# Attention and FFN on one core: operand addresses in SBUF, and who transposes attention's output

### What does this kernel compute?

```python
x = hidden_states                      # (1, 2048, 512), f32
xn = layernorm(x)
# gated delta-rule attention: 8 key heads, 16 value heads of 128
q, k, v = split(silu(causal_conv(xn @ W_qkv)))
z = xn @ W_z
o = recurrent_scan(l2norm(q), l2norm(k), v, g, beta)     # state 128 x 128 per head
og = rmsnorm(o) * norm_weight * silu(z)                  # (2048, 16 * 128)
s = og @ W_out                                           # (2048, 512)
# FFN: 2 experts of 8, chosen from the logits summed over all tokens
h = gelu(xn @ w1[sel] + b1[sel])                         # 2 x (2048, 2048)
y = sum_k rw[:, k] * (h @ w2[sel] + b2[sel])             # (2048, 512)
out = x + s * silu(y)
```

### What was edited?

It has two parts. The tiles that TensorE reads on the left side of SBUF are put at addresses that have one remainder mod 512 bytes: the small tiles (`cvx`, `norms`, `roots`, `c_neg`, `nw`) are moved between them, and a tile `gap` of 224 bytes is added. And TensorE's transposes of `og` in the last stage are taken out. During FFN parts 1 to 13, 64 times, a 512 x 128 piece of `og` is loaded in four transfers that put each 32 x 32 block at its transposed place, VectorE transposes within the 32 x 32 blocks, and the result is stored to a new DRAM tensor `ogT_dram`; the last stage loads its tiles from there, and ScalarE and VectorE make the high and low parts from SBUF instead of PSUM.

```diff
-        for k in ("k", "q"):
-            cvx[k] = alloc(att, f"cvx_{k}", [SB + KW - 1])
         w_hi["v0"], w_lo["v0"] = (alloc(att, f"w_{n}_v0", [ND, P], f32r) for n in ("hi", "lo"))
         E = alloc(att, "E", [CPS, REP * P])
         w_hi["v1"], w_lo["v1"] = (alloc(att, f"w_{n}_v1", [ND, P], f32r) for n in ("hi", "lo"))
         w_hi["z"], w_lo["z"] = (alloc(att, f"w_{n}_z", [ND, REP * HD], f32r) for n in ("hi", "lo"))
-        for k in ("v0", "v1"):
+        for k in ORDER:
             cvx[k] = alloc(att, f"cvx_{k}", [SB + KW - 1])
+        norms = alloc(att, "norms", [4, 2 * CPS])
+        roots = alloc(att, "roots", [4, 2 * CPS])
+        c_neg = alloc(att, "c_neg", [4, CPS, REP])
...
         taps = alloc(att, "taps", [4 * KEY_HEADS, KW])
+        kqT = alloc(att, "kqT", [KQ_LIFE, CPS, 2, P])
+        CP = alloc(att, "CP", [5, NCH, P])
         powers = alloc(att, "powers", [2 * CPS])
...
         p2 = ExitStack()
-        kqT = alloc(p2, "kqT", [KQ_LIFE, CPS, 2, P])
-        CP = alloc(p2, "CP", [5, NCH, P])
-        norms = alloc(p2, "norms", [4, 2 * CPS])
         inv_n = alloc(p2, "inv_n", [CPS])
-        roots = alloc(p2, "roots", [4, 2 * CPS])
-        c_neg = alloc(p2, "c_neg", [4, CPS, REP])
...
         prod = alloc(p2b, "prod", [VM, B32])
+        alloc(p2b, "gap", [56])
         VT = alloc(p2b, "VT", [2, NCH, P])
...
+        swap = ExitStack()
+        og_x = alloc(swap, "og_x", [2, 4 * P])
+        og_y = alloc(swap, "og_y", [2, 4 * P])
+        swap.close()
         og_in = [alloc(top, "og_in0", [HEADS * HD])]
-        nw = alloc(top, "nw", [1])
         fw.update({(n, h, 1): alloc(top, f"ffn_w{n}_{h}1", [ND * FW], f32r) for n in (1, 2) for h in ("hi", "lo")})
         th3 = alloc(top, "th3", [D])
+        nw = alloc(top, "nw", [1])
...
+        def swaps(n):
+            return range(max(SWAPS * (n - 1), 0), min(SWAPS * n, NSWAP))
...
# TensorE
-            def turn_og(t):
-                for m in range(4):
-                    i = 4 * t + m
-                    if m == 0:
-                        pe.wait_ge(S_[f"og_in{t % OG_BUFS}"], 16 * (t // OG_BUFS + 1))
-                    if i >= 4:
-                        pe.wait_ge(S_["ogT_lo"], i - 3)
-                    else:
-                        pe.wait_ge(S_["gelu"], NBLK * NF - 3 + m)
-                    for h in range(4):
-                        r = pe.transpose(bank[m][:, h * P:(h + 1) * P], og_in[t % OG_BUFS][:, (4 * m + h) * P:(4 * m + h + 1) * P], C["ident"])
-                    r.then_inc(S_["turned"], 1)
...
-                else:
-                    turn_og(0)
                 down(j)
             for t in range(NT):
-                if t + 1 < NT:
-                    turn_og(t + 1)
                 finish(t)
...
# ScalarE (VectorE's low part likewise)
-                    act.copy(ogT_hi[:, tb, 4 * m:4 * m + 4, :], bank[m][:, :].rearrange("p (h t) -> p h t", h=4)).then_inc(S_["ogT_hi"], 1)
+                    act.copy(ogT_hi[:, tb, 4 * m:4 * m + 4, :], og_part(t, m)).then_inc(S_["ogT_hi"], 1)
...
# VectorE
+            def swap_og(u):
+                dve.wait_ge(S_[f"og_raw{u % 2}"], 64 * (u // 2 + 1))
+                if u >= 2:
+                    dve.wait_ge(S_[f"og_turned{u % 2}"], 16 * (u // 2))
+                dve.transpose(og_y[:, u % 2, :], og_x[:, u % 2, :]).then_inc(S_["og_swap"], 1)
...
                 down(j)
+                if n:
+                    for u in swaps(n):
+                        if u % SWAPS == sb or (u % SWAPS == NSB and sb == NSB - 1):
+                            swap_og(u)
...
# SyncE
+            def load_swap(u):
+                t0, e = u // HEADS * SB, u % HEADS
+                if u >= 2:
+                    sp.wait_ge(S_["og_swap"], u - 1)
+                for q in range(NQD):
+                    at = e * P + q * B32
+                    src = og_dram[t0:t0 + SB, at:at + B32].rearrange("(b i) j -> i b j", i=B32)
+                    dst = og_x[q * B32:(q + 1) * B32, u % 2, :].rearrange("p (b j) -> p b j", j=B32)
+                    sp.dma_start(dst, src).then_inc(S_[f"og_raw{u % 2}"], 16)
+
+            def store_swap(u):
+                sp.wait_ge(S_["og_swap"], u + 1)
+                t, e = u // HEADS * CPS, u % HEADS
+                dst = ogT_dram[t:t + CPS, :, e, :].rearrange("t p c -> p t c")
+                sp.dma_start(dst, og_y[:, u % 2, :].rearrange("p (t c) -> p t c", t=CPS)).then_inc(S_[f"og_turned{u % 2}"], 16)
...
+            load_swap(0)
+            load_swap(1)
             for n in range(1, len(FPARTS)):
                 load_ffn(n, 1, index)
+                for u in swaps(n - 2):
+                    if u % SWAPS == 0:
+                        store_swap(u)
+                        if u + 2 < NSWAP:
+                            load_swap(u + 2)
                 load_ffn(n, 2, index)
                 if n == 2:
                     load_out(0)
-                    load_og(0)
...
+                for u in swaps(n - 2):
+                    if u % SWAPS:
+                        store_swap(u)
+                        if u + 2 < NSWAP:
+                            load_swap(u + 2)
+            load_og(0)
             load_out(3)
```

More of the change, by code:

```diff
@@ L44 @@
 OG_BUFS = 3
+NSWAP = NSB * HEADS
+SWAPS = 5
 def constants():
@@ L72 @@
 x0 x1 x2 x3 x4 x5 x6 x7 constants constants1 small_weights gate_in w_raw0 w_raw1 og_out0 og_out1
-ffn_bias ffn_bias1 ffn_raw0 ffn_raw1 wo_raw og_in0 og_in1 og_in2 x_res0 x_res1 out0 out1
+ffn_bias ffn_bias1 ffn_raw0 ffn_raw1 wo_raw og_raw0 og_raw1 og_turned0 og_turned1 og_in0 og_in1 og_in2 x_res0 x_res1 out0 out1
 rows_out eg0 eg1 dec0 dec1 begin0 begin1 a_out a_in v_out vt_in
@@ L82 @@
 up_hi gelu ffn_hi gate_tanh wo_hi ogT_hi
-h_lo acc0 acc gate wo_scaled ogT_lo gated
+h_lo acc0 acc gate wo_scaled ogT_lo gated og_swap
 ffn_lo wo_lo out_sum
-up down turned s_sum
+up down s_sum
 """.split()
@@ L104, in build @@
         a_dram = nc.dram_tensor("a_dram", (2, NPROB, B32, B32), f32, kind="Internal").ap()
+        ogT_dram = nc.dram_tensor("ogT_dram", (NT, P, HEADS, P), f32, kind="Internal").ap()
         v_dram = nc.dram_tensor("v_dram", (2, NPROB, B32, B32), f32, kind="Internal").ap()
@@ L252, in fw_rows, with og_part @@
             return fw[m, part, n % 2][:, :].rearrange("p (k n) -> p k n", k=ND if m == 1 else NF)
+        def swaps(n):
+            return range(max(SWAPS * (n - 1), 0), min(SWAPS * n, NSWAP))
+        def og_part(t, m):
+            return og_in[t % OG_BUFS][:, 4 * m * P:4 * (m + 1) * P].rearrange("p (h t) -> p h t", h=4)
         def bc_heads(v):
@@ L1127, in turned_og @@
                 for m in range(4):
-                    act.wait_ge(S_["turned"], 4 * t + m + 1)
+                    if m == 0:
+                        act.wait_ge(S_[f"og_in{t % OG_BUFS}"], 16 * (t // OG_BUFS + 1))
                     if t >= 2 and m == 0:
                         act.wait_ge(S_["s_sum"], t - 1)
-                    act.copy(ogT_hi[:, tb, 4 * m:4 * m + 4, :], bank[m][:, :].rearrange("p (h t) -> p h t", h=4)).then_inc(S_["ogT_hi"], 1)
+                    act.copy(ogT_hi[:, tb, 4 * m:4 * m + 4, :], og_part(t, m)).then_inc(S_["ogT_hi"], 1)
             act.wait_ge(S_["small_weights"], 16)
@@ L1596, in turned_og @@
                     dve.wait_ge(S_["ogT_hi"], 4 * t + m + 1)
-                    dve.tensor_tensor(ogT_lo[:, tb, hs, :], bank[m][:, :].rearrange("p (h t) -> p h t", h=4), ogT_hi[:, tb, hs, :].bitcast(f32), SUB).then_inc(S_["ogT_lo"], 1)
+                    dve.tensor_tensor(ogT_lo[:, tb, hs, :], og_part(t, m), ogT_hi[:, tb, hs, :].bitcast(f32), SUB).then_inc(S_["ogT_lo"], 1)
+            def swap_og(u):
[3 more added lines that the diff above has]
+                dve.transpose(og_y[:, u % 2, :], og_x[:, u % 2, :]).then_inc(S_["og_swap"], 1)
             def finish(t):
@@ L1990, in load_out @@
                 sp.dma_start(wo_raw[:, :, :], w_out[hs.start * HD:hs.stop * HD, :].rearrange("(a p) n -> p a n", p=P)).then_inc(S_["wo_raw"], 16)
+            def load_swap(u):
[12 more added lines that the diff above has]
+                sp.dma_start(dst, og_y[:, u % 2, :].rearrange("p (t c) -> p t c", t=CPS)).then_inc(S_[f"og_turned{u % 2}"], 16)
             def load_og(t):
                 if t >= OG_BUFS:
-                    sp.wait_ge(S_["turned"], 4 * (t - OG_BUFS + 1))
+                    sp.wait_ge(S_["ogT_lo"], 4 * (t - OG_BUFS + 1))
                 elif t:
                     sp.wait_ge(S_["up"], NBLK * NF)
-                sp.dma_start(og_in[t % OG_BUFS][:, :], og_dram[t * P:(t + 1) * P, :]).then_inc(S_[f"og_in{t % OG_BUFS}"], 16)
+                else:
+                    sp.wait_ge(S_["og_turned0"], 16 * (NSWAP // 2))
+                    sp.wait_ge(S_["og_turned1"], 16 * (NSWAP // 2))
+                    sp.wait_ge(S_["og_swap"], NSWAP)
+                sp.dma_start(og_in[t % OG_BUFS][:, :], ogT_dram[t, :, :, :].rearrange("p e c -> p (e c)")).then_inc(S_[f"og_in{t % OG_BUFS}"], 16)
             def load_x(t):
```

### Where does the old version spend its time?

One profiled execution on the slowest core, in us unless ns is written; L12 is line 12 of the kernel. 1 busy time (PEld: TensorE's weight loads), 2 busy tenths in 40 slices (PEclk: granted clock), 3 DMA queues, 4 the chain that ended last, 5 costly groups with the idle time before them and its releaser, 6 DMA issues.

```text
span 2125.1 us, 39639 instructions
## 1 busy us (share of the span) xinstructions
PE 2046.0 (96%) x13986; PEld 1737.0 (82%) x13986; DVE 1297.4 (61%) x3105; ACT 907.5 (43%) x2525; POOL 826.1 (39%) x2123
## 2 busy tenths in 40 slices
PE   5689999999999999999999999999999999999999
PEld 3578888888888888888888778888888888887887
DVE  6768887778778887878776354444444443364222
ACT  4456555455555565555655432222222322232111
POOL 2356666565666666666657210011001110010001
PEclk8889999999999999999999999999999999999999
DMA  4233544444535435343443220000000111022331
GB/s 130 40 74 76 96 87 99 74 97 81 90 90 94 93 81 98 81 103 81 98 78 86 70 80 20 21 31 21 30 20 21 40 31 49 0 89 91 119 119 60
DMA packets 219060, 150.68 MB, mean 71 GB/s; under 512 B 113264, under 2 KB 200176, under 8 KB 216816
## 3 DMA queue, kind: packets, MB, share of 16 engines
q1 hardware_dynamic: 185680, 144.15, 29.0%
q10 hardware_dynamic: 33184, 4.01, 1.2%
HBM read 118.48 MB, written 29.62 MB: 70 GB/s over the span
## 4 chain that ended last, share of the span: by engine, by line
PE 68%; issue 12%; DVE 6%; DMA 5%; POOL 4%; ACT 3%; SPq 2%; ACTq 0%; POOLq 0%; DVEq 0%
PE bank L317 17%; PE bank L319 16%; PE bank L318 16%; DMA VT<-v_dram 4%; PE bank L549 2%; PE bank L558 2%; PE bank L532 2%; PE bank L452 2%; PE bank L540 2%; PE bank L568 2%; PE bank L511 1%; POOL V L1760 1%; PE bank L517 1%; POOL prod L1758 1%; POOL y_out L1809 1%
## 5 line engine op out<-in xcount | busy, mean ns | idle before, releaser
L1758 POOL TENSOR_TENSOR prod<-A_in,V 128x60 f32<-128x60 f32 (+24 forms) x992 | 301.0, 303 | 273.3 <-DMA A_in<-a_dram 203.0
L1760 POOL TENSOR_TENSOR V<-V,prod 128x60 f32<-128x60 f32 (+24 forms) x992 | 310.9, 313 | 77.7
L1097 ACT ACTIVATE hid<-bank,bias 128x512 f32<-128x512 f32 x128 | 88.2, 689 | 458.0 <-PE bank L319 458.0
L1562 DVE TENSOR_TENSOR h_lo<-hid,h_hi 128x512 fp32r<-128x512 f32 x128 | 89.9, 704 | 314.3 <-ACT h_hi L1104 314.1
L1799 POOL TENSOR_TENSOR ffn_w_lo<-ffn_raw,ffn_w_hi 128x1024 fp32r<-128x1024 f32 x32 | 77.7, 2429 | 479.5 <-ACT ffn_w_hi L1087 479.5
L1576 DVE SCALAR_TENSOR_TENSOR gate_acc<-bank,rw,gate_acc 128x512 f32<-128x512 f32 x240 | 177.8, 748 | 63.0 <-PE bank L319 61.3
L317 PE MATMUL bank<-ffn_w_hi,h_hi 128*128 128x512 f32 x512 | 201.0, 393 | 2.7 <-DVE gate_acc L1571 1.6
L317 PE MATMUL bank<-xn_hi,ffn_w_hi 128*128 128x512 f32 x512 | 202.1, 395 | 0.0
L319 PE MATMUL bank<-xn_hi,ffn_w_lo 128*128 128x512 f32 x512 | 201.1, 393 | 0.0
L319 PE MATMUL bank<-ffn_w_hi,h_lo 128*128 128x512 f32 x512 | 200.9, 392 | 0.0
L318 PE MATMUL bank<-xn_lo,ffn_w_hi 128*128 128x512 f32 x512 | 200.9, 392 | 0.0
(11 more groups left out here) (225 smaller groups left out, 5167.1 us busy)
## 6 DMA issues: line engine op xcount, KB each, us to landing
E<-eg_dram SPq DMA_DIRECT2D x64, 256.0 KB, 7.8
A_in<-a_dram SPq DMA_DIRECT2D x32, 512.0 KB, 4.0
decb<-dec_dram SPq DMA_DIRECT2D x128, 128.0 KB, 4.0
og_dram<-og SPq DMA_DIRECT2D x64, 256.0 KB, 2.1
ffn_raw<-w SPq DMA_DIRECT2D x32, 512.0 KB, 3.6
og_in<-og_dram SPq DMA_DIRECT2D x16, 1024.0 KB, 5.3
w_raw<-group_w SPq DMA_DIRECT2D x48, 256.0 KB, 7.6
x_in<-x SPq DMA_DIRECT2D x8, 512.0 KB, 6.4
```

The lines of the kernel that those rows point to most:

```text
L1097: act.activation(hid[:, i % 2, :], bank[i % 4][:, :], ACT.Gelu_apprx_tanh, bias=bias1[:, k, f * NF + ft:f * NF + ft + 1]).then_inc(S_["gel ...
L1562: dve.tensor_tensor(h_lo[:, hb, ft, :], hid[:, i % 2, :], h_hi[:, hb, ft, :].bitcast(f32), SUB).then_inc(S_["h_lo"], 1)
L1758: pool.tensor_tensor(prod[:, 0:m, 0:n], column, V[:, vb, 0:m, j:j + 1].to_broadcast([P, m, n]), MUL).then_inc(S_["product"], 1)
L1760: pool.tensor_tensor(V[:, vb, 0:m, j + 1:B32], V[:, vb, 0:m, j + 1:B32], prod[:, 0:m, 0:n], ADD).then_inc(S_["solve_step"], 1)
```

### What were the times without the change?

| | |
|---|---|
| median of 3 runs | 2127.39 us (2127.2 to 2128.92) |
| profiled execution: its time, its span | 2126.86 us, 2125.1 us |
| TensorE busy (matmul; weight load) | 2046.0 us (96%); 1737.0 us (82%) |
| VectorE, ScalarE, GpSimd busy | 1297.4 us, 907.5 us, 826.1 us |
| DMA | 219,060 packets, 150.68 MB, mean 71 GB/s |
| chain of waits that ended last | TensorE 68%, issue 12%, VectorE 6%, DMA 5%, GpSimd 4% |

### What happened to the run time?

Run time went down by 1.2%.

The changed kernel takes 2102.6 us (median of 4 runs, 2096.46 to 2108.47) where the kernel before took 2127.3 us in the same job: ratio 0.9877, 95% interval 0.9848 to 0.9906, so 1.2% faster. It was forecast faster, but at 2076 us; the time lies above the range. The profiled execution took 2096.46 us, with a span of 2094.7 us; it is the shortest of the four.

A forecast was written before the change was run, and what follows sets the result against it. TensorE was taken to bound every stage the change touches. FFN 7, last-stage transposes 28, start-up hole 3 and attention 14 sum to 52 us off 2127.4, giving 2076 us, range 2061 to 2091.

The forecast's parts named there:

- Parts alternate ... only the remainder of the address differs: FFN: odd parts run slower only through the address remainder; moving `nw` speeds up eight slow parts, 7 us off.
- If some 2,300 split matmuls and a thousand others gain the FFN's 5 ns each: Attention: matmuls whose operands stand at several remainders gain 5 ns each, 14 us off, not directly shown, so 0 to 25.
- The transposes cost 1.5 to 2.3 us a tile, 24 to 36 us in all: Last stage: removing TensorE's 16 transposes a tile saves 24 to 36 us in all, taken as 28.
- the start-up hole ... mostly goes: Start of the last stage: of TensorE's 2.8 us idle in 1915 to 1930, most goes, 3 us off.
- Work added to VectorE or the queues is free unless TensorE waits for it: Stages the change touches: TensorE bounds them, so the added 64 VectorE transposes and 256 KB loads cost nothing unless it waits.
- The strongest way to a slower kernel: FFN: swap loads take 14 us each, VectorE waits in order, 330 us of stall give 2400 us; slower given 0.04.

### Why was the prediction right in direction and 27 us too low?

**The main cause of the gain is TensorE's transposes, gone from the last stage.** A tile there was 48 matmuls and 16 transposes, 255 instructions in 50 us; it is 48 matmuls now, 222 in 50 us. From the first sum in the FFN's last block but one to the end of the kernel it took 219.7 us before and 196.4 after, and 196.0 with the transposes changed alone, at the old addresses: 23 us of the 30.4 us between the spans of the two profiled executions. The second cause is the FFN's odd parts, 174 matmuls in 40 us before and 178 after: with the addresses changed alone the FFN from its second block took 665.8 us instead of 675.6, 10 us. Against this stand 5.6 us lost at and just behind the FFN's start. Four things were off in the forecast's sum of 52 us: no gain came in attention (14 us forecast), the hole ahead of the last stage grew (a gain of 3 forecast), three of the 16 tiles' transposes brought nothing, and the loss at the FFN's start had no term; the FFN's own term was a little too small.

**"Parts alternate ... only the remainder of the address differs": right, and under-sized.** The forecast read 7 us from windows of odd and even parts; it was 9.8. The windows cut across parts, since `up` runs one block ahead: 24 of an odd part's 174 matmuls were of the next, even one. Part by part it is 233.3 against 226.7 ns for a 512-column matmul, 8 x 192 x 6.6 ns = 10 us. That the remainder is the cause was shown by shifting the FFN's tiles by 32 bytes: `up`, whose operands then differed, took 233.4 ns in every part, and `down`, whose operands then agreed, 227.7.

**"If some 2,300 split matmuls and a thousand others gain the FFN's 5 ns each": wrong, and the largest single miss.** It was 14 us of the 52 (3,300 times 5 ns is in fact 16.5 us). With the addresses changed alone, attention ended at 1209.4 us, the same as before; over all the traces it ended between 1206.5 and 1211.6 us with no order by addresses. The FFN's price holds for 512-column products alone, and there in part: those of v went from 233.3 to 229.8 ns from start to start, about 2.7 us over 768 matmuls. The 256-column products of z, 1,536 of them, went the other way, from 117.2 to 119.3 ns at the full clock, about 3 us, which takes the gain of v away again. The other products of attention moved by about 1 ns at most. The price of one shape was carried to others, on no row.

**"The transposes cost 1.5 to 2.3 us a tile, 24 to 36 us in all", and "the start-up hole ... mostly goes": the price was right, the number of tiles that pay and the hole were wrong.** By the starts in the traces it took 12.65 us from one tile's products to the next before and 10.88 after, so the transposes cost 1.77 us a tile, within the forecast's range; that its 28 us are 1.75 for each of 16 tiles is partly luck, since 28 was picked out of 24 to 36. But the hole ahead of the last stage grew: TensorE idled 3.57 us there before and 8.13 after, and its granted clock in the first 10 us of the stage was 0.71. The first matmul of that stage waits for VectorE: four gates, each behind a tanh of ScalarE, then the low parts of `og`, then the last sums. From the sums of the FFN's last block but one to that matmul it took 15.1 us before and 14.7 after, with 32 transposes of TensorE in that time or with none: those of the first two tiles had filled a wait that was there anyway. The third tile's gain went in the lower clock (13.54 us from the first tile's products to the second's before, 13.76 after). So 13 tiles paid, 13 x 1.77 us = 23 us, where the forecast counted 16 and the hole, 31 us. With the four gates moved behind the first two tiles' high and low parts the hole fell to 3.19 us and the stage by 5.5 us.

In that hole VectorE's gate took 4.62 us instead of 0.69 beside a 4.60 us product of GpSimd, in the kernel before as well. The Trainium skill, "SBUF — State Buffer", section "SBUF: two separate sides", says that a VectorE instruction with two SBUF inputs and a GpSimd instruction that reads SBUF take a pair of ports as an exclusive lock for a whole instruction; the trace agrees, as the gate ended 0.55 us behind the end of GpSimd's product.

**"Work added to VectorE or the queues is free unless TensorE waits for it": right within the FFN, and its exception was overlooked.** A swap is the load of a piece of `og` with its blocks in transposed places, VectorE's transpose and the store. Within the FFN the swaps were free: their loads landed in 2.7 us, no transpose waited, and with them the FFN from its second block took the 665.8 us that it took without them, once the first loads were moved. But the first two swaps' eight transfers were issued ahead of the FFN's next weights, 4.38 us of SyncE's time at the one place where those weights were already late. TensorE waited 4.36 us instead of 1.64, and its granted clock was 0.66 over the next 10 us, a mean of the levels of 1.2 and 2.4 GHz. With the eight issues put behind the next two weight loads 5.3 us came back, and from attention's end to the FFN's last block but one it took 686.4 us, 1 us more than without any swap (685.4). The strongest way to a slower kernel, swap loads of 14 us that stall VectorE, did not occur.

In sum, 52 us were forecast: 7 for the FFN's pace, 28 for the transposes, 3 for the hole and 14 for attention. The profiled executions show 9.8 for the FFN's pace, 23.2 for the last stage with its start, a loss of 5.6 at and just behind the FFN's start, and 2.9 in attention, which lies within its spread from trace to trace: 30.4 in all. The medians differ by 24.7 us, since two of the changed kernel's four executions took 11 us longer than the profiled one. Why stays open: beside them the kernel before spread by 1.9 us only, but on another chip it went from 2124 to 2134 us.

### What carries over to other kernels?

Work taken off the engine that bounds a stage pays only where that engine does not wait at that place anyway; look at the start and the end of a stage on their own, and count the tiles between them. The place of a transfer in its queue can matter more than how much it moves: here eight issues ahead of late weights cost 5 us, and the other 62 swaps, within the FFN, cost nothing that could be seen. Two like stretches that run at different pace are good evidence for a change of addresses, but the price belongs to their shape of matmul and is not to be carried to another.

### What was not expected of the hardware?

- In the FFN a float32r matmul of 512 columns starts every 226.7 ns where its two operands stand at one remainder mod 512 bytes (480; 227.7 at 0) and every 233.3 ns where they stand at 0 and 480. In attention v's products took 233.3 ns at 32 and 480 and 229.8 at one remainder. All the slow pairs differ mod 128 too, so which power of two counts is not shown; 64 is out, since 32 and 480 agree mod 64. The Trainium skill, "TensorE: Matmul & The Clock Gate", section "Wait — 56ns, not 53.3ns?", has 215.7 ns from start to start for 512 columns at the full clock; no stretch of this case reaches it, 226.7 ns is the best.
- For the 256-column matmuls of z one remainder was no gain: 119.3 ns with it, in the kernel with the addresses changed alone, and 117.2 without, in the kernel before. Why is open.
- A pause of 4.36 us on TensorE was followed by the lower clock and one of 1.87 us was not, both at the same place of the FFN. Pauses of 8.13 us and of 3.19 us ahead of the last stage were followed by it too (0.71 and 0.83 over 10 us).
